# Two transformer layers with mixture of experts on one core: work moved between VectorE, ScalarE and GpSimd in the second attention, its start and its routing, and a reordered capacity search

## The chip, the cores and the metric

The kernel runs on one core of a Trainium2 chip. The metric is the time of one launch on the device in microseconds (us), as the median of several executions. PE is TensorE, PEld its weight load, DVE VectorE, ACT ScalarE, POOL GpSimd and SP SyncE, which here issues most of the transfers.

## The reference

Two batches of 2048 tokens with 256 channels go through two layers.

```
mod = silu(L0_c) @ L0_wmod -> sa, ca, ga, sb, cb, gb   # ga, gb: magnitude at least 0.25
h = layernorm(x) * (1 + ca) + sa
x = x + ga * gated_linear_attention(h)          # 16 heads of 16, projection after it
h = layernorm(x) * (1 + cb) + sb
scores = softmax(h @ router^T)                  # 8 experts
gate, idx = top_k(scores^T, 513)                # each expert takes 513 tokens of a batch
x = x + gb * scatter_add(gate * (gelu(h[idx] @ w1 + b1) @ w2 + b2))

(the second layer has its own modulation)
h = layernorm(x) * (1 + ca) + sa
q, k, v = (gelu(h @ W1 + b1) @ W2 + b2 for each of the three)
out = (tril(q @ k^T / sqrt(256 * 512))) @ v     # no softmax
x = x + ga * (layernorm(out) * ln_w + ln_b)
h = layernorm(x) * (1 + cb) + sb
e = argmax(h @ centroids^T); alpha = sigmoid(h . centroids[e])
y = h + relu((layernorm(h) * gamma_e + beta_e) @ W1e^T + b1e) @ W2e^T + b2e
x = x + gb * (alpha * y + (1 - alpha) * h)
```

## The kernel before

X, 32 tiles of 128 tokens by 256 channels, stays on the chip. Every engine has a program of its own, and the programs meet at semaphores; the order of the work on each engine is written out by hand.

**First attention and search.** The first layer's attention and its router end at about 296 us. To find the 513 highest scores for each expert and batch, `search_round` (L1003 to L1029) runs 15 rounds. In a round DVE counts how many scores reach each of three candidate thresholds, for two batches (six operations, L1008), PE adds the counts over partitions, and DVE compares the sums with 513 (`took`), forms three new candidates (`cand`), and then brings up to date the threshold reached (`floor_i`, L1025 and L1028) and the size of a digit (`digit_f`, L1026). After it the chosen tokens are packed into lists for 8 experts of 9 blocks with 114 slots.

**First expert layer.** For each expert three runs (`q`) of three blocks each: POOL gathers rows by indirect transfer, PE turns and multiplies them in split f32, ACT applies gelu, DVE adds the second bias (L1167) and scales (L1173), and POOL scatters each block with an add into `acc_dram` (L544). Runs 0 and 1 of an expert hold all slots of batch 0; the third run holds batch 1 alone.

**Between the layers.** After the last block SP loads the second attention's weights and rows (L396 to L401); when all scatters have landed it loads X back in four parts (L405: groups 0, 1, 2 and 3, 4 to 7), and then 8 MB of expert weights `e_w1` (L407). DVE forms row products (L1189), normalises the first group of four tiles (`ln_stats`, L850 to L865; `ln_apply`, L874), and modulates it after PE's transposes (L1213). For each normalisation POOL computes the reciprocal root (L467).

**Second attention.** The 32 tiles are eight groups `g`. The step for `g` projects the group after it (`project`, L1680 to L1702), computes the router logits of the group before it (`h = g - 1`, L1724 to L1741), turns the tiles of the group after the next (L1666), and does the attention of its own four tiles, called quarters in what follows. Each quarter is a scores product (L1730), a state product (L1759), two output products (L1763, L1765), a masked score on DVE (L1272) and a state add on DVE (L1277). Steps run from 0 to 8; step 7 has no projection and step 8 only the features and logits of group 7. In DVE's order a step (`dve_step`) holds the features of group h, the query bias (L1219), the normalisation of group g+2, the value bias (L1225), the normalisation of the features into `feat_n`, the state scaling (L1269), the four quarters with the logits' copy and the modulation (L1213) between them, and the normalisation of the attention output (L1202, L1207). POOL (`pool_step`) does the roots and three operations over 128x1024 a step: feature times row (L592), the add into X (L595) and the output bias into X (L576). SP stores features and X of group h.

**Routing.** After step 8 DVE finds argmax and one-hot for all tokens at once (L1294 to L1304), splits alpha into three bf16 parts, PE counts with f32 products, and DVE works out each token's block and row, and each block's expert. Then in four chunks of eight tiles DVE makes one-hot tiles for block and row (L1365), POOL multiplies the block's one-hot by six payload columns (L623), and PE packs them (L1781). From the packed columns DVE takes the gather and scatter indices and two gates per slot.

**Output blocks.** 39 blocks of 128 rows: POOL gathers rows of `feat_dram` (L634, four buffers), PE turns them, DVE modulates (L1399), ACT copies the block's expert weights, PE does both layers (L1804, L1827), DVE adds the bias and applies the gates (L1413 to L1420), and POOL scatters with an add into the output.

Of the kernel before, what the change touches and what calls it, by code (L numbers as in the profile page):

```python
# [13 lines left out]
def program(nc, d, out):  # L14

    f32, bf16, f32r = mybir.dt.float32, mybir.dt.bfloat16, mybir.dt.float32r
# [26 lines left out]
    with ctx:  # L43
# [8 lines left out]
        feat_dram = nc.dram_tensor("feat_dram", [B * N, C], f32).ap()  # L52
# [6 lines left out]
        o_in = sb("o_in", [P, OB, C], on=l1f)  # L59
# [24 lines left out]
        slot_gate1 = sb("slot_gate1", [P, B, NB1])  # L84
# [101 lines left out]

        e_w1 = sb("e_w1", [P, E, K, F])
        l1a = ExitStack()
        a_w1 = sb("a_w1", [P, 3, K, C], on=l1a)
        a_w2 = sb("a_w2", [P, 3, K, C], on=l1a)  # L190
        a_bias = sb("a_bias", [P, 5, K], on=l1a)
        b2v_row = sb("b2v_row", [P, C], on=l1a)
        ln_rows = sb("ln_rows", [P, 2, C], on=l1a)
        l_row = sb("l_row", [P, B, 2, C], on=l1a)
        keep = sb("keep", [P, G], on=l1a)
        causal = sb("causal", [P, P], on=l1a)
        cent = sb("cent", [P, K, E], on=l1a)
        xa = sb("xa", [P, GT, C], on=l1a)
        aT = sb("aT", [P, K, GN], on=l1a)
        midT = sb("midT", [P, 3, K, GN], on=l1a)  # L200
# [4 lines left out]
        score = sb("score", [P, 2, P], on=l1a)  # L205
# [3 lines left out]
        feat_n = sb("feat_n", [P, GT, C], on=l1a)  # L209
# [5 lines left out]
        best = sb("best", [P, T])  # L215
        alpha = sb("alpha", [P, T])
        alpha_rest = sb("alpha_rest", [P, T])
        top_rank = sb("top_rank", [P, T])
        tie = sb("tie", [P, T, E])
        hot = sb("hot", [P, T, E])  # L220
        in_tile = sb("in_tile", [P, E, T])
        upto = sb("upto", [P, E, T])
        place = sb("place", [P, T, E])
        place_of = sb("place_of", [P, T])
        row_of, block_of = sb("row_of", [P, T]), sb("block_of", [P, T])
        restart = sb("restart", [P, E, T])
        n_blocks, blocks_upto, blocks_before = sb("n_blocks", [P, E]), sb("blocks_upto", [P, E]), sb("blocks_before", [P, E])
        beyond = sb("beyond", [P, NB1, E])
        l1r = ExitStack()
        below = sb("below", [P, P], on=l1r)  # L230
        weight_e = sb("weight_e", [P, E], on=l1r)
        iota_row, iota_block = sb("iota_row", [P, P], on=l1r), sb("iota_block", [P, NB1], on=l1r)
        NP1, CT = 6, 8
        pay1 = sb("pay1", [P, T, NP1], bf16, on=l1r)
        hot_row = sb("hot_row", [P, 2, CT, P], bf16, on=l1r)
        hot_block = sb("hot_block", [P, 2, CT, NB1], bf16, on=l1r)
        hot_pay1 = sb("hot_pay1", [P, 2, CT, NB1, NP1], bf16, on=l1r)
        packed1 = sb("packed1", [P, NB1, NP1], on=l1r)
        slot_free = sb("slot_free", [P, NB1], on=l1r)
        slot_alpha = sb("slot_alpha", [P, NB1], on=l1r)  # L240
        l1r.close()
        w1_now = sb("w1_now", [P, 2, K, F])
# [47 lines left out]
        s_const, s_step, best_tanh, count_ready = sem("s_const"), sem("s_step"), sem("best_tanh"), sem("count_ready")  # L290
        row_hot, block_hot, pay_hot, pack_ready = sem("row_hot"), sem("block_hot"), sem("pay_hot"), sem("pack_ready")
        o_gathered, o_scattered = [sem(f"o_gathered{u}") for u in range(OB)], [sem(f"o_scattered{u}") for u in range(2)]
        o_turned, oT_modulated, o_mid_ready, o_midT_made = sem("o_turned"), sem("oT_modulated"), sem("o_mid_ready"), sem("o_midT_made")
        w1_copied = sem("w1_copied")
# [15 lines left out]
        PARTS = ((0, 1), (1, 2), (2, GB), (GB, G))  # L310

# [32 lines left out]
        def _(sp):  # L344
# [49 lines left out]
            sp.wait_ge(f_made, NB0 * E)  # L394
# [7 lines left out]
            for u in range(2):  # L402
                sp.wait_ge(scattered[u], 16 * JB * E * JB // 2)
# [66 lines left out]
        def _(pool):  # L470
# [99 lines left out]
            def x_of(g):  # L570
                return X[:, bass.ds(g * GT, GT)]
# [1300 lines left out]
```

## Time and profile before

| | |
|---|---|
| median of three runs | 1568.12 us (1566.1 to 1568.88) |
| profiled execution, its own time | 1568.5 us |
| its span | 1566.7 us |
| busy: PE, DVE, ACT, POOL | 1324.6, 930.3, 523.1, 514.1 us |
| share of the chain that ended last | PE 54%, issue 29%, DVE 10%, POOL 4% |

The span is measured from the first to the last instruction of the profiled execution. A share over the whole span is an average over stages with different limits, so the stages are looked at one by one.

### The profile page before, as it was taken

To read this page: it belongs to the slowest core of one execution; us is meant where nothing else is said; L and a number is where in the kernel's file an instruction comes from. 1 tells how busy PE (TensorE), PEld (TensorE's weight loads), DVE (VectorE), ACT (ScalarE), POOL (GpSimd) and SP (SyncE) were. 2 spreads that over 40 slices of the span, in tenths; PEclk is the share of its full clock that TensorE was granted. 3 is DMA by queue.
4 is the path that set the end of the run, shared out by engine and by line. 5 is a ranking of instruction groups with operands and counts; after the bars stand their busy time and mean duration, and the time that the engine had idled before them with its cause. 6 is when DMAs were issued, how large, how long until landed. Compare 5 with 4: busy or idle time off the path is not lost.

```text
span 1566.7 us, 23487 instructions
## 1 busy us (share of the span) xinstructions
PE 1324.6 (85%) x7698; PEld 1102.3 (70%) x7699; DVE 930.3 (59%) x2447; ACT 523.1 (33%) x1015; POOL 514.1 (33%) x370
## 2 busy tenths in 40 slices
PE   8988898524399999999994998888896269999997
PEld 4566457314399999999994465665565269999996
DVE  3476557789766665766664177767766833333332
ACT  2322232110055546546541211111110045555553
POOL 1001000106755555655542022222222433333332
PEclk9998899665589999999997998999997579999998
DMA  6003001400034424443326400000000431212220
GB/s 225 1 1 108 1 0 50 140 0 0 15 95 98 94 42 99 93 96 68 72 28 182 206 0 27 28 27 27 27 28 27 187 107 32 38 30 35 38 31 11
DMA packets 81084, 94.55 MB, mean 60 GB/s; under 512 B 24608, under 2 KB 72240, under 8 KB 78720
## 3 DMA queue, kind: packets, MB, share of 16 engines
q1 hardware_dynamic: 43584, 67.49, 12.3%
q0 software_dynamic: 37440, 26.30, 10.5%
q8 instruction: 33, 0.54, 0.1%
q14 instruction: 27, 0.22, 0.0%
HBM read 64.22 MB, written 30.29 MB: 60 GB/s over the span
## 4 chain that ended last, share of the span: by engine, by line
PE 54%; issue 29%; DVE 10%; POOL 4%; DMA 1%; DVEq 0%; SPq 0%; POOLq 0%; ACT 0%
PE bank L1631 12%; PE bank L1804 9%; PE bank L1646 9%; PE bank L1827 9%; PE bank L1651 4%; PE bank L1680 3%; DVE hot_lo L1091 2%; DVE count_out L1008 1%; PE bank L1759 1%; POOL rstd L467 1%; PE bank L1763 1%; PE bank L1613 1%; PE bank L1684 1%; DVE stat L854 1%; PE bank L1689 1%
## 5 line engine op out<-in xcount | busy, mean ns | idle before, releaser
L467 POOL TENSOR_TENSOR rstd<-var_eps,half 128x4 f32<-128x4 f32 x48 | 52.2, 1087 | 546.9 <-DVE var_eps L865 546.9
L544 POOL DMA_INDIRECT acc_dram<-y_out,slot_tok x72 | 146.6, 2036 | 74.2 <-DVE y_out L1173 54.2
L729 ACT ACTIVATE hid_hi<-bank,b_now 128x342 fp32r<-128x342 f32 x192 | 105.3, 548 | 182.2 <-PE bank L1631 182.2
L1154 DVE TENSOR_TENSOR hid_lo<-hid,hid_hi 128x342 fp32r<-128x342 f32 x192 | 98.1, 516 | 84.9 <-ACT hid L733 83.9
L1804 PE MATMUL bank<-oT,w_now 128*128 128x128 f32 x1248 | 147.8, 277 | 0.0
L1804 PEld LDWEIGHTS bank<-oT,w_now 128*128 128x128 f32 x1248 | 144.7, 194 | 0.1
L1646 PE MATMUL bank<-w_hi,hid_hi 128*114 128x256 f32 x576 | 141.0, 284 | 0.0
L1827 PE MATMUL bank<-e_w,o_midT 128*128 x624 | 141.0, 379 | 0.0
L1646 PE MATMUL bank<-w_lo,hid_hi 128*114 128x256 f32 x576 | 139.3, 280 | 0.0
L1631 PE MATMUL bank<-pT_hi,w_hi 128*128 128x342 f32 x384 | 125.7, 327 | 2.9 <-DVE pT_lo L1126 2.9
L788 ACT ACTIVATE o_midT<-bank,o_b 128x128 f32<-128x128 f32 x312 | 85.2, 383 | 128.5 <-DVE o_b L1393 123.3
L1827 PEld LDWEIGHTS bank<-e_w,o_midT 128*128 128x128 f32 x624 | 115.7, 190 | 14.1
L532 POOL DMA_INDIRECT picked<-norm_dram,slot_tok x72 | 87.2, 1211 | 115.4 <-PE bank L1613 96.0
L1631 PE MATMUL bank<-pT_lo,w_hi 128*128 128x342 f32 x384 | 124.8, 325 | 0.0
L1631 PE MATMUL bank<-pT_hi,w_lo 128*128 128x342 f32 x384 | 123.8, 322 | 0.0
L640 POOL DMA_INDIRECT y_dram<-o_out,slot_to x39 | 61.8, 1585 | 182.0 <-DVE o_out L1420 182.0
L733 ACT ACTIVATE hid<-bank,b_now 128x342 f32<-128x342 f32 x192 | 103.8, 540 | 0.4 <-DVE hid_lo L1154 0.4
L1646 PEld LDWEIGHTS bank<-w_lo,hid_hi 128*114 128x114 f32 x576 | 101.8, 177 | 0.0
L1646 PEld LDWEIGHTS bank<-w_hi,hid_hi 128*114 128x114 f32 x576 | 101.7, 177 | 0.0
L750 ACT ACTIVATE midT<-bank,a_bias 128x512 f32<-128x512 f32 x48 | 33.0, 687 | 199.1 <-PE bank L1680 199.1
L1680 PE MATMUL bank<-aT,a_w 128*128 128x512 f32 x192 | 86.8, 610 | 2.3 <-DVE aT L1213 2.3
L776 ACT ACTIVATE w_now<-e_w 128x2048 f32 x39 | 76.2, 1956 | 34.0 <-DVE slot_gate L1380 34.0
(305 smaller groups left out, 2682.1 us busy)
## 6 DMA issues: line engine op xcount, KB each, us to landing
w_raw<-L_ffn_w_in SPq DMA_DIRECT2D x16, 1024.0 KB, 7.4
e_w<-ew_in SPq DMA_DIRECT2D x16, 1024.0 KB, 15.0
norm_dram<-xn SPq DMA_DIRECT2D x8, 512.0 KB, 3.0
acc_dram<-X SPq DMA_DIRECT2D x8, 512.0 KB, 3.8
feat_dram<-feat_n SPq DMA_DIRECT2D x8, 512.0 KB, 3.0
y_dram<-X SPq DMA_DIRECT2D x8, 512.0 KB, 3.9
X<-L_attn_x_in SPq DMA_DIRECT2D x1, 2048.0 KB, 17.0
X<-acc_dram SPq DMA_DIRECT2D x1, 2048.0 KB, 14.0
```

The lines of the kernel that those rows point to most:

```text
L532: nc.gpsimd.indirect_dma_start(out=picked[0:RB, q % 2, j], out_offset=None, in_=norm_dram, in_offset=bass.IndirectOffsetOnAxis(ap=slot_tok ...
L544: nc.gpsimd.indirect_dma_start(out=acc_dram, out_offset=bass.IndirectOffsetOnAxis(ap=slot_tok[0:RB, blk // NB0, blk % NB0:blk % NB0 + 1], ...
L729: nc.scalar.activation(hid_hi[:, m], bank[2 + m % 4][:, 0:RN], ACT.Gelu, bias=b1_now[:, v, m:m + 1]).then_inc(hid_hi_made, 1)
L733: nc.scalar.activation(hid[:, m % 4], bank[2 + m % 4][:, 0:RN], ACT.Gelu, bias=b1_now[:, v, m:m + 1]).then_inc(hid_made, 1)
L776: nc.scalar.activation(w1_now[:, u], e_w1[:, bass.ds(e, 1)].rearrange("p e k f -> p (e k) f"), ACT.Copy).then_inc(w1_copied, 1)
L788: nc.scalar.activation(o_midT[:, u, m], bank[1 + m // 2][:, (m % 2) * P:(m % 2 + 1) * P], ACT.Relu, bias=o_b1[:, u, m:m + 1]).then_inc(o_m ...
L1154: nc.vector.tensor_tensor(hid_lo[:, m], hid[:, m % 4], hid_hi[:, m].bitcast(f32), ALU.subtract).then_inc(hid_lo_made, 1)
L1631: last = nc.tensor.matmul(bank[2 + m % 4][:, 0:RN], w[:, v, 0, k * F + m * P:k * F + (m + 1) * P], p[:, s % 2, k], start=k == 0 and n == 0 ...
L1646: nc.tensor.matmul(to, hid_hi[:, m, j * RB:(j + 1) * RB], w[:, v, 1, m * C:(m + 1) * C], start=m == 0 and w is w_hi, stop=False)
L1680: last = nc.tensor.matmul(bank[2 + i % 2][:], a_w1[:, a, k, m * P:(m + 1) * P], aT[:, k], start=k == 0, stop=k == K - 1)
L1804: last = nc.tensor.matmul(bank[1 + m // 2][:, (m % 2) * P:(m % 2 + 1) * P], w1_now[:, u, k, m * P:(m + 1) * P], oT1[:, u, k], start=k == 0 ...
L1827: last = nc.tensor.matmul(bank[5 + u][:, 0:C], o_midT[:, u, m], e_w2[:, bass.ds(e, 1), m].rearrange("p e c -> p (e c)"), start=m == 0, sto ...
```

## The change

Five places are edited.

- **Search:** the updates of `floor_i` and `digit_f` move from the end of a round to behind the six counts of the next round. `digit_f` starts four times larger, `took` and `took_xor` start at zero, and the last two updates stand behind the loop.
- **Between the layers:** the weights' loads wait only until the last raw weights have been split, X's first three parts only for the scatters of batch 0's rows, and DVE does the row products and the first group's statistics ahead of the last block's bias add. `e_w1` follows X and the last block. Buffers are placed anew so that these can overlap.
- **Second attention:** POOL keeps only the roots. The three 128x1024 operations go to DVE, the modulation and the query bias go from DVE to ACT (the query's scale goes into its bias beforehand). Tiles' statistics and their application are taken apart in DVE's order. In step 7 the features of group 6 stand between the quarters. One-hots and the tanh of the best logit are made in each step for its group; the tanh is stored as a 257th column with the features.
- **Routing:** counts use bf16, in two products instead of three. One token number replaces the six payload columns; DVE multiplies it in and POOL has no part. The index arithmetic is shorter, and block experts are found behind the first chunk.
- **Output blocks:** the gate is computed in the block from the gathered 257th column and a half per batch (`gate_now`).

```
@@ search_round, behind the six counts
+  floor_i ^= took[2]; digit_f *= 0.25        (both moved from the end of the round)
   digit_i >>= 2
+  floor_i ^= took_xor                        (moved)
   next_i = digit_i ^ floor_i
   took = (bank[1] >= CAP) * digit_f
   ...
   cand = next_i ^ took_xor
```

```
-            sp.wait_ge(f_made, NB0 * E)
+            sp.wait_ge(w_lo_made, 4 * E)
...
             for n, (g0, g1) in enumerate(PARTS):
+                if n == 0:
+                    sp.wait_ge(scattered[0], 16 * JB * RUNS // 2)
+                    sp.wait_ge(scattered[1], 16 * JB * (RUNS // 2 - 1))
+                if g0 == GB:
+                    sp.wait_ge(scattered[1], 16 * JB * RUNS // 2)
                 sp.dma_start(X[:, g0 * GT:g1 * GT], acc_v[:, g0 * GT:g1 * GT]).then_inc(x_back[n], 16)
+            sp.wait_ge(f_made, NB0 * E)
...
+                            if last and n_last(s, j):
+                                next_layer_rows()
+                                dve.wait_ge(x_back[0], 16)
+                                ln_stats(tiles_of(0), NL0)
```

```
+                def add_features():
+                    nc.vector.tensor_tensor(feat_gb[:], feat[:], all_tiles(h, 4), ALU.mult).then_inc(fg_step, 1)
+                    dve.wait_ge(fg_step, 2 * h + 1)
+                    nc.vector.tensor_tensor(x_of(h), x_of(h), feat_gb[:], ALU.add).then_inc(fg_step, 1)
...
+                    ln_stats(tiles_of(g + 2), n_next)
+                if n_x is not None and not alone:
+                    add_features()
                 if ahead:
                     v_done(g + 1, 1 - u)
+                if n_next is not None:
+                    ln_apply(tiles_of(g + 2), xa_tiles, n_next, before=(aT_ready, K * (g + 2)))
+                    add_ln_bias(g + 2)
+                if n_x is not None and not alone:
+                    ln_stats(feat_tiles, n_f)
...
+                    if alone:
+                        if j == 0:
+                            ln_stats(tiles_of(h), n_x)
+                        elif j == 1:
+                            features()
+                        elif j == 2:
+                            ln_stats(feat_tiles, n_f)
+                        else:
+                            feat_done()
+                            add_features()
+                    elif j == 0 and n_x is not None:
+                        feat_done()
```

```
+            dve.wait_ge(s_step, HOTS + 1)
+            dve.wait_ge(feat_stored, 16 * G)
             nc.vector.tensor_tensor_scan(upto[:].rearrange("p e t -> p (e t)"), restart[:].rearrange("p t e -> p (t e)"),
...
+            for c in range(T // CT):
+                if c >= 2:
+                    dve.wait_ge(pack_ready, c - 1)
+                over_tiles(hot_block, iota_block, NB1, block_of, c).then_inc(block_hot, 1)
+                over_tiles(hot_row, iota_row, P, row_of, c).then_inc(row_hot, 1)
+                dve.wait_ge(block_hot, c + 1)
+                nc.vector.tensor_tensor(hot_id[:, c % 2], hot_block[:, c % 2],
+                                        tok_id[:, c * CT:(c + 1) * CT].rearrange("p (t o) -> p t o", o=1).to_broadcast([P, CT, NB1]), ALU.mult).then_inc(id_hot, 1)
```

## Rows read from the trace of the kernel before

**Rows 1.** Busy time per stretch (us, instructions), granted clock, DMA share, GB/s.
```profile
1054.20:1098.60 44.40, 38.59 (x154) 25.98 (x153) 32.34 (x84) 7.67 (x12) 11.24 (x7) 0.92 0.07 24
1271.00:1556.00 285.00, 284.29 (x1947) 266.06 (x1945) 100.87 (x269) 151.81 (x349) 94.52 (x73) 0.99 0.20 32
```
**Rows 2.** DVE's timeline in one search round: start, us, engine, line, operation.
```profile
303.26 0.17 DVE L1023 TENSOR_TENSOR cand<-next_i,took_xor 128x6 int32<-128x6 int32 x1
...
303.62 0.16 DVE L1028 TENSOR_TENSOR floor_i<-floor_i,took_xor 128x2 int32<-128x2 int32 x1
304.01 0.34 DVE L1008 TENSOR_SCALAR_CACHE_REDUCE count_out<-probT,cand 128x128 bf16<-128x128 f32 x1 [0.23 <-DVE floor_i L1028]
...
305.61 0.17 DVE L1011 TENSOR_SCALAR digit_i<-digit_i 128x6 int32<-128x6 int32 x1
305.81 0.17 DVE L1013 TENSOR_TENSOR next_i<-digit_i,floor_i 128x6 int32<-128x6 int32 x1
306.10 0.16 DVE L1017 SCALAR_TENSOR_TENSOR took<-bank,digit_f 128x6 int32<-128x6 f32 x1
```
**Rows 3.** The timeline between the layers.
```profile
837.11 0.42 DVE L1167 TENSOR_TENSOR y_b<-bank,b_row 114x256 f32<-114x256 f32 x1 [1.90 <-PE bank L1651]
...
846.98 2.77 SPq L405 DMA_DIRECT2D X<-acc_dram  x4
...
849.74 0.76 DVE L1189 TENSOR_TENSOR l_row<-ln_rows,row 128x256 f32<-128x256 f32 x2 [11.69 <-DMA ln_rows<-L_attn_ln_b_in]
...
855.81 1.38 DVE L874 TENSOR_SCALAR xa<-X,mean,rstd 128x256 f32<-128x256 f32 x4 [1.24 <-POOL rstd L467]
...
859.57 13.53 PE L1680 MATMUL bank<-aT,a_w 128*128 128x512 f32 x24 [1.00 <-DVE aT L1213]
```
**Rows 4.** PE's timeline in a step inside and in step 6.
```profile
1086.23 2.07 PE L1759 MATMUL bank<-av_tok,ak_tok 128*128 128x256 f32 x4 [4.12 <-DVE state L1269]
...
1142.98 9.60 PE L1680 MATMUL bank<-aT,a_w 128*128 128x512 f32 x22
...
1168.73 1.43 PE L1759 MATMUL bank<-av_tok,ak_tok 128*128 128x256 f32 x4
...
1173.10 1.03 PE L1759 MATMUL bank<-av_tok,ak_tok 128*128 128x256 f32 x4
...
1175.70 1.03 PE L1759 MATMUL bank<-av_tok,ak_tok 128*128 128x256 f32 x4
```
**Rows 5.** DVE and POOL beside each other in an inner step.
```profile
1080.20 5.35 DVE L874 TENSOR_SCALAR feat_n<-feat,mean,rstd 128x256 f32<-128x256 f32 x4 [1.19 <-POOL rstd L467]
...
1080.06 2.35 POOL L595 TENSOR_TENSOR X<-X,a_out 128x1024 f32 x1
```
**Rows 6.** DVE's timeline in steps 7 and 8.
```profile
1180.77 1.42 DVE L854 BATCH_NORM_STATS2 stat<-bank 128x6 f32<-128x256 f32 x4
...
1212.19 1.42 DVE L854 BATCH_NORM_STATS2 stat<-bank 128x6 f32<-128x256 f32 x4
...
1217.77 0.42 DVE L854 BATCH_NORM_STATS2 stat<-X 128x6 f32<-128x256 f32 x1
...
1223.32 0.42 DVE L854 BATCH_NORM_STATS2 stat<-feat 128x6 f32<-128x256 f32 x1
```
**Rows 7.** DVE's and POOL's timeline in the routing.
```profile
1233.10 0.42 DVE L1304 TENSOR_TENSOR hot<-tie,top_rank 128x256 f32<-128x256 f32 x1
...
1242.44 0.48 DVE L1365 TENSOR_TENSOR hot_block<-iota_block,block_of 128x312 bf16<-128x312 f32 x1
1242.84 1.22 DVE L1365 TENSOR_TENSOR hot_row<-iota_row,row_of 128x1024 bf16<-128x1024 f32 x1
...
1253.95 3.00 DVE L1365 TENSOR_TENSOR hot_block<-iota_block,block_of 128x312 bf16<-128x312 f32 x1 [0.54 <-PE bank L1781]
...
1265.63 1.07 POOL L634 DMA_INDIRECT o_in<-feat_dram,slot_from  x1 [4.33 <-DVE slot_gate L1380]
```
**Rows 8.** The page's DMA issues: KB each, median us from issue to landing.
```profile
e_w<-ew_in SPq DMA_DIRECT2D x16, 1024.0 KB, 15.0
...
feat_dram<-feat_n SPq DMA_DIRECT2D x8, 512.0 KB, 3.0
```

More of the change, by code:

```diff
@@ L457, in blocks1, with blocks4 @@
                 block(n, n % 2, n // 2)
+        def blocks4(eng, block):
+            for n in range(OB):
+                block(n, n, 0)
+            with eng.Fori(1, NB1 // OB) as i:
+                for a in range(OB):
+                    block(OB * i + a, a, i)
+            for n in range(NB1 // OB * OB, NB1):
+                block(n, n % OB, n // OB)
         def l1_row(b, a):
@@ L644, in _ @@
                 gather1(n)
+            pool.wait_ge(s_step, SLOTS1 + 7)
             for n in range(NB1):
@@ L1272, in dve_step @@
                     nc.vector.tensor_tensor(score[:, j % 2], bank[4][:, (j % 2) * P:(j % 2 + 1) * P], causal[:], ALU.mult).then_inc(sc_made, 1)
-                    if j == 0:
+                    if j == 0 and not alone:
                         logits_done()
@@ L1717, in pe_step, with turn_feat @@
                     project(g + 1, 1 - u)
-                if not first:
+                alone = isinstance(g, int) and g == G - 1
+                def turn_feat():
                     for k in range(K):
@@ L1725, in pe_step, with route @@
                         last.then_inc(fT_ready, 1)
+                def route():
+                    pe.wait_ge(fT_made, K * (h + 1))
+                    pe.wait_ge(kk_made, K * (g + 2) if ahead else K * G)
+                    if last_step:
+                        pe.wait_ge(logit_made, h)
+                    for j in range(GT):
+                        for k in range(K):
+                            last = nc.tensor.matmul(bank[2][:, j * E:(j + 1) * E], featT[:, k, j * P:(j + 1) * P], cent[:, k],
+                                                    start=k == 0, stop=k == K - 1)
+                    last.then_inc(rl_ready, 1)
+                if not first and not alone:
+                    turn_feat()
                 def scores(j):
@@ L1735, in pe_step @@
                     scores(0)
-                if not first:
-                    pe.wait_ge(fT_made, K * (h + 1))
-                    pe.wait_ge(kk_made, K * (g + 2) if ahead else K * G)
-                    for j in range(GT):
-                        for k in range(K):
-                            last = nc.tensor.matmul(bank[2][:, j * E:(j + 1) * E], featT[:, k, j * P:(j + 1) * P], cent[:, k],
-                                                    start=k == 0, stop=k == K - 1)
-                    last.then_inc(rl_ready, 1)
+                if not first and not alone:
+                    route()
                 if last_step:
```

466 lines of the change are left out of this document (225 added, 241 removed).

## The prediction, made before the changed kernel was run

> **What bounds the kernel now.** I cut the span into stages at the starts of projections and at waits, asked for busy time per stage, then read each stage's timeline for the wait that ends last. The search (300 to 352 us) is DVE alone [rows 2]. From 425 to 838 PE runs the first expert layer at full clock and nothing of the change touches it. Then comes a hole: the last expert block's bias is added at 837.11, yet the first projection starts at 859.57, because weights, row products and X are all fetched after the last scatter has landed; X is requested at 846.98 [rows 3]. The second attention has nine steps; the inner ones take 44.4 us each with PE busy 38.6 [rows 1]. PE stands 4.12 us in each of them before its state product, behind DVE [rows 4]. DVE is there because four feature normalisations take 5.35 us while POOL runs 2.35 us adds beside them; the same four on an undisturbed DVE take 1.38 [rows 3, 5]. The two last steps are a DVE chain [rows 6]. Routing, from the last one-hot at 1233.10 to the first gather at 1265.63, alternates DVE and POOL [rows 7]. The 39 output blocks are PE (284.3 of 285 us) [rows 1].
>
> **The search.** A round now runs candidate 303.26, three updates, next count 304.01: 0.75 us. With the updates gone the count follows the candidate as it follows the last update now, 303.62 to 304.01: 0.39. At best it comes 0.20 behind, the spacing of dependent operations (305.61 to 305.81). So 0.36 to 0.55 is saved. Behind the counts now stand digit shift, next, take: 305.61 to 306.10, 0.49, part of it the sum by PE. In their place come three independent operations (0.08 apart), then floor, next and take, each 0.20 behind the other: 0.75 to 0.84, so 0.26 to 0.35 is added [rows 2]. The updates are not hidden for nothing: PE's sum covers only 0.29 of them. I take 0.10 a round saved, 15 rounds, less 0.4 for the two updates behind the loop: **1.1 saved**, bounds -0.5 (a loss) and +4.
>
> **Between the layers.** Weights come when the last raw expert weights have been split, X's first parts when all but the last three scatters have landed; both then lie tens and some five us ahead of use. Into DVE's queue ahead of the last block come the row products and statistics. Before, they ran from 849.74 to the root wait that ends at 855.81, 4.8 us without that wait, of which the state memset (0.5) stays out: 4.3. DVE is free from 835.21 (the 1.90 idle in front of 837.11), so statistics end at 839.5, the last block's two operations (0.95) at 840.45, the root (1.24) at 840.75. Queued behind this work is the last scatter, 2.3 us later than now; only X's last part waits for it, first used two steps later. The normalised tile starts at 840.75 instead of 855.81, and PE's projection keeps its distance of 3.76: **15.1 saved** [rows 3]. ACT now does the modulation, two operations near DVE's time. In SP's queue the eleven small loads now stand behind the last weight split and pass nothing; they meet gathers, which have slack. POOL's two masks move ahead of its last scatter, into its idle time. The 8 MB of first weights are asked for when the last scatter has landed, at about the 849.8 of now, and no longer share the engines with X. The projection itself started at the low clock before (13.53) and I let it do so again; if the clock survives the shorter hole, 3 more.
>
> **Attention steps 1 to 5.** POOL keeps only roots. DVE loses the 6.0 us of being blocked (two groups of four) and 3.0 of modulation and query work that goes to idle ACT, and gains three adds over 128x1024, 1.15 to 1.22 each by the row of the same size, and five small routing operations, about 1.1 [rows 3, 5, 7]. Adding these up in DVE's order from a projection's start: out-norm 5.6, statistics and features 5.6, statistics 2.2, multiply and add 2.45, value bias 17.4 (PE's values come then), tile 18.8, add 20.0, statistics 22.2, state scaling 22.7. PE needs the state product about 26.6 in, so its 4.12 wait goes. Step 6 already shows a step without waits for DVE: 1142.98 to 1168.73 for projections, transposes and logits, 4.37 for the first quarter, 2.60 for each of three more: 37.9; the inner steps turn one more tile, 0.87: 38.8 [rows 4]. Against 44.4 that is 5.6 in each of five steps: **28.0 saved**; steps 0 and 6 keep theirs. The first quarter costs 4.37 instead of 2.60 because PE's granted clock is halved there although PE did not idle before it: short transposes and 8-column products preceded. I keep this 1.77 in every step. Bounds: 8.9 more saved if the clock holds; if DVE comes late by 3 us a step, 15 less.
>
> The bound that speaks against moving adds to DVE is the root. POOL's root is asked for just when DVE starts the feature multiply; if one must wait for the other, DVE is 1.0 us later, and my order leaves 0.8 to 1.0 before the first state add is missed. In the trace, DVE's normalisation is blocked by POOL's long add [rows 5]. The Trainium skill (SBUF — State Buffer, Who interferes with whom; and its summary) says that a DVE operation in a two-port mode, or with two SBUF inputs beside a GpSimd operation that reads SBUF, excludes GpSimd for its whole length. The trace agrees for the long add; by the rule the step is at most 0.5 longer, 2.5 us in the sum.
>
> **Steps 7 and 8.** DVE sets both. Today from step 6's output statistics (1180.77) to the one-hot's end (1233.52) is 52.75. Step 7's features move between its four quarters. Out-norm 5.6 brings 1186.35; then state scaling, scores, product at the half clock and state add 3.5; statistics 2.2; score and state 1.05; features 3.45; 0.9; statistics 2.2; 0.9; root 0.4, features out 1.4, multiply and add 2.45: 1204.8. Out-norm 5.6, logits 1.3, statistics and features 5.55, multiply and add 2.45, statistics, root and features out 4.85, logits 1.3: 1225.85. **7.7 saved**; the blocked 3.4 us normalisations are part of it [rows 5, 6]. It was PE waiting for DVE, then DVE for PE; now DVE never stops. Bounds 4 and 11.
>
> **Routing.** From the one-hot's end to its first block comparison is 8.9 us now. Leaving: the alpha operations and the f32 count, 1.4; a subtraction that now fills a wait, 0.2; the expert table (1.2), which moves behind the first chunk. Coming: the scan now waits for the last feature store, whose issue waits for ACT's tanh and stands behind the base store in SP's queue; 3.0 to landing makes the scan 1.3 later. 7.4. A chunk now costs 4.7 because POOL's products block DVE's comparisons (3.00 instead of 0.48); new: 0.40, 1.14 and 0.40, four times, 7.8, and the table 1.3. Pack and copy 1.3, index arithmetic 1.1, POOL's start 0.9. Sum 19.8 against 32.1 (1233.52 to 1265.63): **12.3 saved** [rows 7, 8]. Bounds 8 and 15. Given back: the second weights are loaded as now, eight transfers with 15.0 to landing, 23 us in all, and the first gathers now fall into them; 2.8 to landing could be 5. I take 2.0. The gate operation adds 0.2 twice at the start. **2.3 lost**, bounds 0.4 and 8. Inside a block it hides under PE's 7.25.
>
> Rows grow from 1024 to 1028 bytes. The store lands in 3.0 now [rows 8]; bounds 3.0 and 6.0 (each row as two). 
>
> **Sum.** 1.1 + 15.1 + 28.0 + 7.7 + 12.3 - 2.3 = 61.9 off the profiled execution's 1568.5 (span 1566.7 and 1.8 around it; the median is 1568.12, 0.4 below): 1506.6, stated as **1507**.
>
> **Rivals.** (a) As above, 1500 to 1514: 0.58. (b) DVE becomes the pacer of the attention steps: its four in-quarter operations push the score multiply behind PE. For: only about 1 us slack after the routing operations. Against: DVE is busy 32.3 us a step now [rows 1]; less 9.0, plus 4.6, is 27.9 in 38.8. At 42 us a step, 3.2 more in each of five, 16 are lost: 1522. 0.20. (c) The clock no longer halves in steps 1 to 5 and at the hole, as in step 0, which has no logits: 8.9 + 3 less: 1495. Against: step 6. 0.12. (d) Gathers and the longer store are slow at routing, 6 to 10 us: 1515. 0.07. (e) Slower than before: 1028-byte rows are gathered so slowly that the blocks follow the gather. Four buffers give a gather 29 us; 2.8 are used. It decides from 8.84 us a block (62 spread over 39 blocks of 7.25), with no slack in a queue to hide it: 1575 at 9.0. 0.02. (f) The search moves work without gain, and one of the other parts is undone by an unseen wait: 1535 to 1568. 0.01.
>
> **Numbers.** 1494 to 1522 takes in (a), most of (c) and (d) and half of (b). A difference below 0.2%, 3 us, can't be told from none. Faster 0.97, same 0.01, slower 0.02.
>
> **What would show it.** Rounds of 3.2 us in the search. The projection at about 844.5. Projections 38.8 apart, PE's wait before the state product gone, clock still halved at the first quarter. POOL with roots only, and the four feature normalisations at 1.4. One-hot to gather 20 us. Blocks 7.25. Wrong would be: PE waiting for scores or state adds inside the quarters; a scan standing long for the store; the first blocks waiting for gathers.

## The result and the profile after

The changed kernel takes 1492.42 us (1491.52 to 1493.2) beside 1567.11 for the kernel before: a ratio of 0.9527 with a 95% interval of 0.9505 to 0.9550. The forecast was 1507, with a range from 1494: the time lies 14.6 us under the forecast and 1.6 under the range. The profiled execution has a span of 1491.3 us beside 1566.7, 75.4 less where 61.9 was forecast. What bounds the kernel now is read from two lines of the profile's page: first the busy times, then the shares of the chain that ended last.

```profile
PE 1300.1 (87%) x7694; PEld 1086.4 (73%) x7695; DVE 901.7 (60%) x2516; ACT 543.7 (36%) x1054; POOL 448.2 (30%) x341
PE 65%; issue 21%; DVE 10%; ACT 1%; DMA 1%; POOL 1%; DVEq 0%; POOLq 0%; ACTq 0%; SPq 0%
```

PE's share of the chain rises from 54% to 65%, issue falls from 29% to 21%. To see where 75.4 us went, the same events are read from both timelines and subtracted:

| stage, from event to event | before | after | saved | forecast |
|---|---|---|---|---|
| start to the search's first count | 300.70 | 297.70 | 3.0 | 0 |
| to the first expert layer's first product | 132.3 | 129.7 | 2.6 | 1.1 |
| first expert layer, to PE's last products | 403.0 | 399.8 | 3.2 | 0 |
| to the first projection | 23.6 | 8.7 | 14.9 | 15.1 |
| to step 6's output statistics | 321.2 | 286.4 | 34.8 | 28.0 |
| steps 7 and 8, to the end of the last one-hot | 52.75 | 45.8 | 7.0 | 7.7 |
| routing, to the first gather | 32.1 | 19.0 | 13.1 | 12.3 |
| to the first block's products | 5.2 | 9.1 | -3.9 | -2.3 |
| output blocks and tail | 295.9 | 295.1 | 0.7 | 0 |

The surplus of 13.5 is 6.8 in the attention steps, 6.2 in two stages that the edit hardly touches, 1.5 in the search, and -1.0 in the rest.

**The inner steps** answer to [rows 1]. The windows of two neighbouring steps and of the blocks:

```profile
1009.53:1047.84 38.31, 37.53 (x154) 25.82 (x153) 28.06 (x88) 10.58 (x17) 5.37 (x4) 0.96 0.08 27
1047.84:1084.47 36.63, 35.85 (x153) 24.40 (x152) 28.15 (x88) 10.48 (x17) 5.46 (x4) 1.00 0.08 29
1196.17:1472.97 276.80, 276.80 (x1916) 259.78 (x1915) 104.63 (x301) 150.01 (x344) 92.48 (x72) 0.99 0.21 34
```

Both steps hold the same work; one is 1.68 us longer and its granted clock is 0.96 instead of 1.00. PE's timeline, answering to [rows 4], shows the place:

```profile
1035.28 1.91 PE L1717 MATMUL bank<-ident,xa 128*128 128x128 f32 x8
1036.98 1.91 PE L1820 MATMUL bank<-av_tok,ak_tok 128*128 128x256 f32 x4
...
1073.59 1.07 PE L1717 MATMUL bank<-ident,xa 128*128 128x128 f32 x8
1074.50 1.03 PE L1820 MATMUL bank<-av_tok,ak_tok 128*128 128x256 f32 x4
...
1128.48 2.04 PE L1820 MATMUL bank<-av_tok,ak_tok 128*128 128x256 f32 x4 [5.90 <-DVE state L1325]
```

The 4.12 us wait before the state product is gone in the inner steps. Transposes and product take 1.91 each at the low level (1.2 GHz) and 1.07 and 1.03 at the high one (2.4 GHz). The last line is step 7, which has no projection to cover DVE's output normalisation.

**The search** answers to [rows 2]. In DVE's timeline the count follows the candidate at 0.21, and floor and next fill nearly all of PE's sum:

```profile
300.60 0.17 DVE L1037 TENSOR_TENSOR cand<-next_i,took_xor 128x6 int32<-128x6 int32 x1
300.81 0.35 DVE L1018 TENSOR_SCALAR_CACHE_REDUCE count_out<-probT,cand 128x128 bf16<-128x128 f32 x1
...
302.41 0.16 DVE L1021 TENSOR_TENSOR floor_i<-floor_i,took 128x2 int32<-128x2 int32 x1
...
302.95 0.17 DVE L1027 TENSOR_TENSOR next_i<-digit_i,floor_i 128x6 int32<-128x6 int32 x1
303.24 0.17 DVE L1031 SCALAR_TENSOR_TENSOR took<-bank,digit_f 128x6 int32<-128x6 f32 x1
```

**Between the layers**, answering to [rows 3]: SP asks for X before PE ends (827.17), DVE's statistics stand ahead of the last block's bias, and the projection still starts at the low clock.

```profile
818.90 18.86 SPq L413 DMA_DIRECT2D X<-acc_dram  x4
...
828.28 0.41 DVE L863 BATCH_NORM_STATS2 stat<-X 128x6 f32<-128x256 f32 x1
...
830.41 0.41 DVE L1199 TENSOR_TENSOR y_b<-bank,b_row 114x256 f32<-114x256 f32 x1
...
831.76 1.75 DVE L883 TENSOR_SCALAR xa<-X,mean,rstd 128x256 f32<-128x256 f32 x4 [0.42 <-POOL rstd L492]
...
835.86 12.98 PE L1731 MATMUL bank<-aT,a_w 128*128 128x512 f32 x24 [0.96 <-ACT aT L754]
```

**Steps 7 and 8, and the routing**, answer to [rows 5 to 7], on DVE and POOL. The feature normalisation takes 1.38; the scan waits 1.48 for the last feature store; a chunk is three short operations and no POOL.

```profile
1130.56 0.69 DVE L1333 TENSOR_TENSOR state<-bank,state 128x512 f32<-128x512 f32 x1 [2.03 <-PE bank L1820]
...
1143.34 1.38 DVE L883 TENSOR_SCALAR feat_n<-feat,mean,rstd 128x256 f32<-128x256 f32 x4 [0.39 <-POOL rstd L492]
...
1167.87 0.19 DVE L1317 TENSOR_TENSOR hot<-tie,top_rank 128x32 bf16<-128x32 f32 x1
...
1170.74 0.69 DVE L1362 TENSOR_TENSOR_SCAN upto<-prob,in_tile 128x256 f32<-128x256 f32 x1 [1.48 <-DMA feat_dram<-feat_n]
...
1175.56 0.48 DVE L1398 TENSOR_TENSOR hot_block<-iota_block,block_of 128x312 f16<-128x312 f32 x1
...
1187.10 1.07 POOL L623 DMA_INDIRECT o_in<-feat_dram,slot_from  x1 [21.86 <-DVE slot_to L1428]
```

**Transfers**, answering to [rows 8]; the last line is of the block gathers, 39 of them, and was 2.7/2.8/4.0 before.

```profile
e_w<-ew_in SPq DMA_DIRECT2D x16, 1024.0 KB, 15.3
feat_dram<-feat_n SPq DMA_DIRECT2D x8, 514.0 KB, 3.5
...
DMA to landing us min/median/max: 2.7/2.8/6.6
```

### The profile page after: what moved, and what is told of

The parts are those of the page before. It is cut to its first block, busy times and chain, and to the rows that moved or that the text cites. A ratio compares the mean times of both kernels' runs of the same rounds, so it can differ in the third digit from the quotient of the medians.

```text
span 1491.3 us, 23453 instructions
## 1 busy us (share of the span) xinstructions
PE 1300.1 (87%) x7694; PEld 1086.4 (73%) x7695; DVE 901.7 (60%) x2516; ACT 543.7 (36%) x1054; POOL 448.2 (30%) x341
## 4 chain that ended last, share of the span: by engine, by line
PE 65%; issue 21%; DVE 10%; ACT 1%; DMA 1%; POOL 1%; DVEq 0%; POOLq 0%; ACTq 0%; SPq 0%
PE bank L1682 12%; PE bank L1865 9%; PE bank L1888 9%; PE bank L1697 9%; PE bank L1731 6%; PE bank L1702 4%; DVE hot_lo L1105 2%; PE bank L1820 2%; PE bank L1824 2%; PE bank L1740 2%; PE bank L1747 2%; PE bank L1735 2%; DVE count_out L1018 1%; PE bank L1664 1%; PE bank L1826 1%
## 5 line engine op out<-in xcount | busy, mean ns | idle before, releaser
L492 POOL TENSOR_TENSOR rstd<-var_eps,half 128x4 f32<-128x4 f32 x48 | 57.7, 1203 | 555.6 <-DVE var_eps L874 555.6
L1463 DVE TENSOR_TENSOR o_y<-bank,o_b 128x256 f32<-128x256 f32 x39 | 16.6, 425 | 122.9 <-PE bank L1888 122.9
```

## The experiments

All were timed beside the kernel before, which took 1564.0 to 1564.7 in these four sets. A difference to the changed kernel is made from the ratios times 1564.4, against e9's ratio. With intervals of about 0.0013 on each side, a difference in time of less than some 3 us can't be told from none; differences between stages are read from the traces.

| | median, us | ratio to before, 95% |
|---|---|---|
| e1 before + 32 bytes | 1562.11 | 0.9984 (0.9975 to 0.9992) |
| e2 before + search | 1561.0 | 0.9981 (0.9973 to 0.9990) |
| e13 before, normalisation later | 1534.78 | 0.9799 (0.9777 to 0.9821) |
| e3 changed, X late | 1503.76 | 0.9606 (0.9592 to 0.9620) |
| e4 changed, 32 bytes back | 1494.24 | 0.9553 (0.9540 to 0.9565) |
| e5 changed, additions on POOL | 1494.02 | 0.9551 (0.9537 to 0.9566) |
| e6 changed, modulation on DVE | 1493.32 | 0.9542 (0.9528 to 0.9557) |
| e7 changed, logits later | 1487.88 | 0.9510 (0.9497 to 0.9523) |
| e8 changed, rows of 1088 bytes | 1493.32 | 0.9543 (0.9528 to 0.9557) |
| e9 changed, unaltered | 1492.25 | 0.9538 (0.9525 to 0.9551) |
| e10 changed, old division of engines | 1491.55 | 0.9537 (0.9522 to 0.9552) |
| e11 changed, gathers ahead of loads | 1499.8 | 0.9588 (0.9574 to 0.9602) |
| e12 changed, row products earlier | 1487.06 | 0.9508 (0.9495 to 0.9521) |
| e14 changed, DVE's old order | 1491.99 | 0.9531 (0.9514 to 0.9547) |
| e15 changed, state scaled first | 1492.46 | 0.9539 (0.9526 to 0.9552) |
| e16 e7 + e12 + e15 | 1483.99 | 0.9485 (0.9470 to 0.9500) |

### The stages that the edit does not touch: e1, e4, e9

In the changed kernel a tile of 32 bytes (`gate_now`) stands ahead of all first-layer buffers.

```
e1 (on the kernel before)      e4 (on the changed kernel)
+  spare = sb("spare", [P, 8]) -  gate_now = ... (behind batch_half)
                               +  gate_now = ... (behind packed1)
```

> The kernel before with one unused tile of 32 bytes a partition, so that all first-layer buffers lie 32 bytes later, as they do in the changed kernel; nothing else. Theory A (buffer addresses): the first expert layer falls from 16.81 to 16.64 us a run of three blocks, 2 to 3 us in all, and perhaps part of the 3.0 us by which the changed kernel reaches the search earlier. Theory B (chance of the clock, or instruction addresses): no change, within 1 us, 16.81 stays.

> The changed kernel with its 32-byte tile gate_now moved behind all first-layer buffers, so that these lie where they lay before. Theory A (buffer addresses): the first expert layer is back at 16.81 us a run, the kernel 2 to 5 us slower than the changed one, 1495 to 1497. Theory B: no change, 1492.5 within 1 us.

> The changed kernel once more, unaltered, beside the other runs of this set. It is the yardstick for differences of 2 to 5 us: its first ratio was 0.9527 with an interval of 0.9505 to 0.9550, against runs of the kernel before of 1562.5 to 1568.9. Expected 0.954, since the kernel before ran at 1564.2 to 1564.7 in the two sets since.

The first expert layer takes 403.0 us before and 399.4 in e1, 399.8 in the changed kernel and 402.0 in e4. The product's own instances, in a run that takes 16.63 in the changed kernel and one that takes 16.81 in e4 (ns: least, median, longest):

```profile
L1682 PE MATMUL bank<-pT_hi,w_hi x16: 317/322/323, 612.4 to 619.5; 128*128 128x342 f32 x16
```
```profile
L1682 PE MATMUL bank<-pT_hi,w_hi x16: 322/322/337, 613.4 to 620.6; 128*128 128x342 f32 x16
```

The longest is 337 instead of 323, and every second run takes 16.81 in e4 and 16.82 before, but 16.63 in the changed kernel and in e1. So the 32 bytes are worth the 2.2 us between 402.0 and 399.8; the times of the whole kernel (e4 against e9: 2.3) are too close to show it. Which buffer's address does it, and why, is open. e1 is 2.5 us faster than before (1.3 to 3.9). The other 1.0 us of the 3.2 is the clock: in the changed kernel's first run of products the low level ends 3.6 us after their start, in the kernel before 5.9.

The 3.0 us at the start are not of the change. Of 18 profiles, 14 reach the search at 296.6 to 298.2 and four at 300.7 to 300.9; before, e7, e13 and e15 are the four. With the change e7 is late and e9 is not; without it e13 is late and e1 is not. They part at 104 us, where the same products run with the clock at 1.00 (the changed kernel) or 0.89 (e15):

```profile
104.00:120.00 16.00, 15.54 (x86) 12.10 (x87) 12.90 (x46) 4.16 (x10) 1.01 (x1) 1.00 0.03 9
```
```profile
104.00:120.00 16.00, 15.16 (x74) 11.92 (x74) 11.70 (x43) 3.06 (x8) 1.01 (x1) 0.89 0.00 1
```

### The search alone: e2

```
the search's hunk of the change, applied to the kernel before
```

> The kernel before with the search's edit alone. My prediction had 1.1 us saved (0.10 a round, less 0.4). Theory after the trace: 0.20 a round since the count follows the candidate at 0.21, less 0.4 behind the loop, 2.6 us saved. Rival: more than that, 4 and over, if the other 3 us before the search and the faster first expert layer came with this edit too.

3.0 us saved (1.6 to 4.2). From its first count to the first operation behind it the search takes 48.7 instead of 51.0 (48.4 in the changed kernel), and the first expert layer stays at 401.9. The forecast's 1.1 lies outside that interval, the 2.6 of the changed kernel's trace inside.

One round in every trace is longer, since PE has two-column modulation products (L1485 of the changed kernel) under way and makes the sum of the counts behind them. That round takes 3.76 us before and 3.74 in the changed kernel, so it leaves the 2.6 as they are; in e1, e7, e15 and e16 it takes 5.0 to 5.7. Their profiled executions are up to 1.9 us longer for this alone.

### Between the layers: e3 and e12

```
e3:  X's first part waits for all scatters; ln_stats(tiles_of(0)) behind the last block
e12:
+    if last and n_last(s, j + 1):
+        next_layer_rows()
     if last and n_last(s, j):
-        next_layer_rows()
         dve.wait_ge(x_back[0], 16)
         ln_stats(tiles_of(0), NL0)
```

> The changed kernel, but X is fetched only when all scatters have landed, and the first group's statistics and root follow the last block; the weights and the row products keep their early places. Theory A (the X round trip sets the hole): nearly all of the 14.9 us comes back, 12 to 15 slower than the changed kernel, about 1506. Theory B (weights and row products were half of it): 5 to 9 slower, 1499.

> The changed kernel with the row products one block earlier, in DVE's 1.9 us of idle time ahead of the last block but one. Theory A: the first group's statistics start 2 us earlier, the last block's bias and the normalised tile follow 2 us earlier, the first projection at 6.7 instead of 8.7 behind PE's last product, 2 faster. Theory B (X's first part has not landed by then, or PE waits for another thing): 0 to 0.5.

e3 is 10.6 us slower than e9. From PE's last products to the projection it takes 19.4, between 23.6 before and 8.7 after: X's early fetch is worth 10.7, the early weights and row products 4.2. The 23.6 vary: the same stage takes 22.4 in e2, 23.8 in e13 and 24.8 in e1. Most of it was the X round trip, less than theory A had.

e12 is 4.7 us faster where 2 were expected. In its timeline the hole is 6.9 (825.99 to 832.91), 1.8 less:

```profile
825.99 1.11 PE L1703 MATMUL bank<-w_hi,hid_lo 128*114 128x256 f32 x8
...
832.91 2.90 PE L1732 MATMUL bank<-aT,a_w 128*128 128x512 f32 x3 [0.96 <-ACT aT L754]
```

In the same trace 0.9 more is in the first projection and 3.0 between the last projection's start and the last one-hot (80.4 instead of 83.4). There the low clock that the changed kernel has in step 6 at 24 to 29 us from the projection is missing, and the pause in step 7 comes sooner to its end. So 1.8 is the move, and the rest is the clock. The low clock in step 6 is missing in e10 and e14 too (36.1 from the last projection to the output statistics instead of 37.8), with other edits. That the earlier start brings the better levels every time isn't shown: e12 has one trace.

### The attention steps: e5, e6, e10, e13, e14

My sum gave all of the steps' gain to the division of the engines. These five undo the parts.

```
e5:   the three 128x1024 operations in pool_step, as before; modulation on ACT
e6:   modulate_x and q_done in dve_step, as before; additions on DVE
e10:  both
e13 (on the kernel before):
-     layer_norm(feat_tiles, feat_n, n_f)        (ahead of the state scaling)
+     ln_stats(feat_tiles, n_f)                  (there)
+     ln_apply(feat_tiles, feat_n, n_f)          (behind the first quarter's state add)
e14:  layer_norm of the next tiles whole, v_done, statistics and normalisation of
      the features, then the state scaling: the old order, with the new division
```

> The changed kernel with the three additions and products over 128x1024 back on POOL, in the order they had before; modulation and query bias stay on ACT. DVE is relieved of 3.6 us a step and blocked again while POOL runs its 2.35 us operations. Theory A (blocking was the cost): feature normalisations at 5 us again, inner steps of 40 to 43 us instead of 37.6, steps 7 and 8 about 3 longer: 10 to 30 slower than the changed kernel, 1503 to 1520. Theory B (the gain came from ACT's share, the adds are neutral): inner steps stay at 37 to 38.5, at most 3 slower.

> The changed kernel with modulation and query bias back on DVE (four operations, 3.0 us a step), the additions stay on DVE. Theory A (my prediction's DVE order, with 1 us of slack): DVE is 2 us late in each of six steps, inner steps 39.5 to 41, 10 to 18 slower than the changed kernel. Theory B (DVE has slack enough, PE bounds): at most 3 slower.

> The changed kernel with both divisions undone: additions and products back on POOL, modulation and query bias back on DVE, as in the kernel before; the new order of DVE's work in a step stays. Theory A (the order is what took the 4.12 us wait away, the division of engines is worth little while PE bounds): inner steps of 37 to 38.5 us, within 5 of the changed kernel. Theory B (either division alone gave enough slack, both undone do not): inner steps of 40 to 44, 12 to 30 slower.

> The kernel before, with one thing moved: the four feature normalisations (L874 into feat_n, with their wait for the root) stand behind the first quarter's state add instead of ahead of the state scaling; in step 8 they stay first. POOL and DVE keep their shares. Theory A (place, not share): PE's 4.12 us wait before the state product goes in five inner steps, which fall from 44.4 to 38 to 41 us: 15 to 30 faster than the kernel before. Theory B (share): DVE is still blocked by POOL's additions, only later in the quarters, and the steps stay within 1.5 us of 44.4: at most 8 faster.

> The changed kernel with its new division of engines, but with DVE's old order inside the steps: next tiles normalised whole, value bias, feature statistics, root and normalisation, all ahead of the state scaling. Step 7 keeps its new order. By my prediction's own sum (DVE at 22.7 when PE needs it at 26.6; the old order adds two root waits of 1.2 and 1.4 of normalisation) DVE would still be in time: inner steps 37 to 38.5, within 4 of the changed kernel: division and order each suffice. Rival (order alone did it): steps of 40 to 44, 12 to 35 slower.

The five inner steps, from projection to projection:

| | us | mean |
|---|---|---|
| before | 44.67, 44.51, 44.45, 44.40, 44.40 | 44.5 |
| changed | 38.32, 36.63, 38.32, 38.31, 36.63 | 37.6 |
| e5 | 38.32, 36.63, 38.32, 38.30, 36.64 | 37.6 |
| e6 | 38.32, 36.87, 38.59, 37.44, 36.91 | 37.6 |
| e10 | 38.31, 36.80, 38.31, 36.64, 38.31 | 37.7 |
| e13 | 39.41, 38.12, 39.42, 38.11, 38.09 | 38.6 |
| e14 | 38.31, 37.12, 38.36, 37.69, 37.22 | 37.7 |

Undoing the division, one half (e5, e6) or both (e10), costs nothing that can be told. Moving one normalisation in the kernel before (e13), with no work taken from DVE or POOL, brings 31 us of its own (28 to 35), a little over the 15 to 30 expected: in its trace 29.3 in the five steps and 2.7 behind them. But the division alone, in the old order (e14), brings all of it too. Each suffices, because PE is the bound as soon as the state scaling is not the last thing in DVE's queue behind a blocked normalisation. In e14 the slack is used up, and PE waits 0.31 for DVE:

```profile
1074.30 0.48 DVE L1326 TENSOR_SCALAR state<-state,keep 128x512 f32<-128x512 f32 x1
...
1074.84 1.13 PE L1819 MATMUL bank<-av_tok,ak_tok 128*128 128x256 f32 x4 [0.31 <-DVE state L1326]
```

In e13 POOL's additions still stand beside DVE's work, but they meet another part of it. DVE's normalisation takes 2.34, and none of it is waited for:

```profile
1065.95 2.35 POOL L576 TENSOR_TENSOR X<-X,l_row 128x1024 f32 x1
...
1067.09 2.34 DVE L874 TENSOR_SCALAR feat_n<-feat,mean,rstd 128x256 f32<-128x256 f32 x4
...
1065.32 1.03 PE L1765 MATMUL bank<-av_tok,ak_tok 128*128 128x256 f32 x4
```

In e10 an addition on POOL meets two of DVE's small routing operations:

```profile
1071.59 0.19 DVE L1317 TENSOR_REDUCE best<-logit 128x4 f32<-128x32 f32 x1
1071.82 1.24 DVE L1319 TENSOR_TENSOR tie<-logit,best 128x32 f32<-128x32 f32 x1
...
1070.66 2.35 POOL L616 TENSOR_TENSOR X<-X,l_row 128x1024 f32 x1
```

The reduction, with one input, runs its 0.19 inside the addition. The comparison, with two inputs in SBUF, ends only at 1073.06, as the addition does (1073.01), 1.24 for an operation of 0.19. By the Trainium skill (SBUF — State Buffer, Who interferes with whom) that is the exclusive lock, for DVE's operations with two SBUF inputs and not for reductions: the trace agrees in both.

### The clock in the steps: e7

```
 scores(0)
-route()                       (sixteen 8-column products)
 turn_x(next tiles)            (ACT's modulation now waits for route)
 quarter 0
+route()                       (DVE takes the logits in quarter 1)
```

> The changed kernel with PE's sixteen 8-column logit products moved from ahead of the transposes of the next tiles to behind the first quarter; ACT's modulation waits for them. Theory A (the run of short transposes and 8-column products is what lets the granted clock fall, 1.7 us each time, in three of five inner steps and step 6): the clock stays full in all steps, 5 to 8 faster than the changed kernel. Theory B (how often it falls depends on how the steps' lengths fall, not on this place): the clock falls in two to five of them as before, within 3 us of the changed kernel. Theory C: the modulation and DVE's logits come late and the steps get longer, 3 or more slower.

4.4 us faster than e9, a little under the 5 to 8 of theory A. The steps are 36.64, 36.94, 36.72, 36.74 and 36.74, with no fall of the clock in any of them nor in step 6. The state product runs at the high level behind the transposes, the 8-column products between full ones:

```profile
1035.04 1.10 PE L1719 MATMUL bank<-ident,xa 128*128 128x128 f32 x8 [0.42 <-ACT aT L771]
1035.98 1.03 PE L1823 MATMUL bank<-av_tok,ak_tok 128*128 128x256 f32 x4
...
1038.14 1.85 PE L1789 MATMUL bank<-cent,aT 128*128 128x8 f32 x16
```

In e16, with the same move, they are 36.64, 36.99, 36.72, 36.73 and 36.74. So theory A's cause holds: the clock falls behind the run of transposes and 8-column products, and not behind the transposes alone. In the other variants of the changed kernel, which keep that run, it falls in one (e4) to three of the five steps. From the first projection to step 6's output statistics e7's trace takes 279.6 and e9's 286.3, 6.7 less; the profiled execution hides it, since it reaches the search 3.6 us later and has the long search round.

### Gathers and rows: e8, e11

```
e8:   feat_dram, feat_n and o_in with C + 16 columns instead of C + 1
e11:
 for e in range(E):
+    if e == 5: sp.wait_ge(o_gathered[0], 16); sp.wait_ge(o_gathered[1], 16)
     sp.dma_start(e_w2[:, e], ...)
```

> The changed kernel with feature rows of 1088 bytes instead of 1028, so that each starts on a multiple of 64 bytes; the 15 added columns are zeros, stored and gathered with the rest. By the estimate from the Trainium skill unaligned rows cost 1 us in the last store and 1 in the first gather: store back from 3.5 to 3.1 or less, 1 to 2 faster in the sum. Rival (the bytes and the number of pieces count, not where they start): store and gathers no faster, 0 to 1 slower.

> The changed kernel, but the last three of the eight 1 MB loads of second weights wait until the first two gathers have landed. Theory A (the gathers queue behind these loads, 6.6 instead of 2.8 us to landing): first gather lands in 3 to 4, the first block's products start 3 us earlier, 2 to 4 faster. Theory B (the loads then end late): five loads end about 1187, three more from 1190 to 1199, and the second layer of block 0 waits for them from 1201 minus 3; gain 0 to 1. Rival: the gathers' time is not contention; landing stays 6, no change.

With rows of 1088 bytes the store lands in 3.0 instead of the 3.5 of the changed kernel (3.4 to 3.7 in its other variants), though it moves more:

```profile
feat_dram<-feat_n SPq DMA_DIRECT2D x8, 544.0 KB, 3.0
```

The scan then waits 1.33 instead of 1.48; the gathers stay at 2.8, the slowest at 6.7. No gain in the time.

e11 is 7.8 us slower than e9. PE's timeline shows the first gather landing early and the next wait opening behind it:

```profile
1190.31 0.66 PE L1858 MATMUL bank<-ident,o_in 128*128 128x128 f32 x2 [5.08 <-DMA o_in<-feat_dram,slot_from]
...
1192.48 5.18 PE L1868 MATMUL bank<-oT,w_now 128*128 128x128 f32 x32
1203.65 0.69 PE L1858 MATMUL bank<-ident,o_in 128*128 128x128 f32 x2 [5.98 <-DMA e_w<-ew_in]
```

The first products start 5.2 behind the gather instead of 8.1 (e9). The first two gathers land in 2.8 and 2.9; the fourth and fifth, when the loads run again, in 5.8 and 7.9. So the 6.6 us were contention with the second weights' loads. But the weights are then what PE lacks, for 6.0 us at 1203.65, and the pause brings the low clock into the second block (6.13 for products of 3.74). Holding three loads up doesn't give back the 3.9 us lost at the gathers, since PE needs their bytes right behind. Other ways to share the queue weren't tried.

### Two more tries for a faster kernel: e15, e16

```
e15, before step 6's output normalisation (DVE); PE makes the product at once:
+    if g == G - 2: state[0] *= keep[g + 1]
e16: e7, e12 and e15 together
```

> The changed kernel; before step 6's output normalisation DVE scales the state for step 7, and PE makes step 7's first state product at once instead of 5.9 us later. Theory A: DVE's 2.03 us wait for that product goes, 2 faster. Theory B (PE's shorter pause lets the clock stay up): 2 to 4 more. Rival: DVE sets the end anyway and waits for PE's output products instead: 0 to 1.

> The changed kernel with three moves together: row products one block earlier (2 to 5 us alone), the logit products behind the first quarter (3 to 5 alone), the state scaled before the last output normalisation (2 expected). Sum of the parts: 1483, if they add up; 1486 if the clock's gains are the same ones counted twice.

e15 changes nothing. The state product runs 5.7 us earlier, but the output products wait for the normalisation (4.33), the clock falls all the same, and DVE's 2.03 us wait comes back in the next quarter as 0.80 and 1.41:

```profile
1127.37 1.13 PE L1826 MATMUL bank<-av_tok,ak_tok 128*128 128x256 f32 x4 [0.21 <-DVE state L1264]
1132.83 2.08 PE L1832 MATMUL bank<-state,aqT 128*128 128x256 f32 x4 [4.33 <-DVE X L1228]
```

e16 takes 1483.99 us and is the fastest, 8.3 under e9. The shares of e12 and e7 (4.7 and 4.4) give 9.1, and 3 us can't be told from none: whether they add up in full, or the clock's gains are in part the same, stays open.

## Why the prediction was off

The change saved more than forecast, 75.4 us of the span where 61.9 was summed. Most parts of the mechanism came true; the terms below, each as it was put, add up to the surplus of 13.5.

**The base.** The sum was made off a profiled execution of 1568.5. Its search starts at 300.70, in the course that four profiles of 18 take; the kernel before had a median of 1564.0 to 1564.7 later. 3.0 us of the profiled difference are this.

**Search: 1.1, measured 2.6.** The term that was mis-sized is the count's distance from the candidate: I took it as it follows the last update, 0.39, and named 0.20 as the best; it is 0.21. What stands behind the counts came out as summed: 0.83 from the first floor update to the next take, where 0.75 to 0.84 was said.

**First expert layer: 0, measured 3.2.** "Nothing of the change touches it" failed. The buffers in it moved by 32 bytes: 2.2 us by e1 and e4. 1.0 is the clock's rise.

**Between the layers: 15.1, measured 14.9.** The normalised tile came 4.6 behind the start of PE's last products (831.76 less 827.17) where my sum had 4.8, and the projection 4.1 behind it where I had 3.8. That is the normalisation of the four tiles: it takes 1.75 beside POOL's last scatter (issued at 831.86), and took 1.38 before and in e3, where POOL is idle. ACT's modulation costs no more than DVE's did: PE waits 0.96 for it, and 1.00 before. The clock did start low (12.98). e3 shows that two thirds of it hang on X.

**Attention steps: 28.0, measured 34.8.** PE's wait went, POOL has roots only, the normalisation takes 1.4 as said. The step that failed is "I keep this 1.77 in every step". The clock falls in three of five steps, and two without the fall take 1.7 less each: 3.4 us more saved. A step with the fall is 38.31 where 38.8 was said, 0.5 less in each: I had counted four quarters of 2.60 with a score product (0.44) in each, and the first one's lies ahead of them. That makes 2.4 more. What is left is 0.6 in the first projection and 0.4 by the old steps' mean of 44.5, where I took 44.4. The reason given, DVE relieved by the new division, holds as one of two: e14 shows that it suffices, e10 that it isn't needed. The reading missed that in a queue the place of the state scaling is worth as much as all the work in front of it: 29.3 us by e13, for one moved normalisation. Rival (b), DVE as pacer, had 0.20; in e14 it begins, with PE's wait of 0.31. Rival (c), no halving at 1495, was the nearest; it came true for two of five steps, and in e7 and e16 for all five. At the hole the clock started low in these too.

**Root and port.** Of the four roots of an inner step one meets DVE's feature multiply and add. It takes 1.92 to 1.97 us (1.92 from 1024.38 on, beside the multiply that starts at 1024.22), the others 1.01 to 1.26; where it doesn't meet them (e14), the same root takes 1.01. So the root loses 0.9, DVE's multiply beside it keeps its 1.22, and nothing waits for the root: the step isn't longer. By the Trainium skill's rule the step was to be at most 0.5 longer, and the trace stays within that.

**Steps 7 and 8: 7.7, measured 7.0. Routing: 12.3, measured 13.1.** Both near the terms given. In step 7, though, DVE still waits for PE, 2.03, 0.57 and 0.83, where I wrote that it never stops: the step takes 24.9 where 24.0 was summed.

**Given back: 2.3, measured 3.9.** The gathers' landing in the loads was taken as 5 and is 6.6. The block itself hides the gate.

**Rows.** The store lands 0.5 later and the gathers no later. The estimate from the Trainium skill (DMA: Bandwidth & Descriptors, How a descriptor splits into AXI transactions) had 1 and 1: the direction agrees for the store, the size for neither. The count in it was wrong too. Pieces begin at 256-byte boundaries by that section, so a row of 1028 bytes takes five pieces wherever it starts, not six. A row of 1088 bytes takes five as well and starts on such a boundary only every fourth time, yet e8 has all of the 0.5 back. The number of pieces doesn't explain it, and what does is open.

## What to carry to other kernels

When an engine waits for one short operation at the end of another engine's queue, first move that operation or what stands ahead of it: one normalisation moved behind its need was worth as much as a new division of three engines. The two gains don't add, since PE bounds both; so undo each before giving a gain to it. Before a sum of small terms is trusted to 1%, take the base from several executions, and give buffers of untouched stages their old addresses.

## What the runs showed of the hardware

- The granted clock falls behind a run of transposes and 8-column products in one to three of five equal steps, 1.7 us each; with 256-column products between them it did in none of ten (e7, e16).
- Moving work by 1.8 us brought 4.7 (e12); in its trace the rest is that low levels of the clock were missing.
- A shift of all buffers by 32 bytes changes the longest of the 128x342 products from 337 to 323 ns and the first expert layer by 2.2 us (e1, e4).
- The stretch up to the search, the same work in all 18 profiles, ends at about 297.5 or about 300.8 us; the two part at 104 us, by the clock there (1.00 or 0.89).
- A gather that takes 2.8 us takes 6.6 while eight 1 MB loads are under way, 2.8 and 2.9 when they pause and up to 7.9 when they run again (e11).
- A comparison on DVE with two inputs in SBUF took 1.24 us instead of 0.19 until POOL's addition ended; a reduction inside the same addition took 0.19 (e10). The other way round, a root on POOL took 1.92 to 1.97 beside DVE's multiply with two inputs in SBUF, and 1.01 away from it (e14).
